# A transformer kernel on eight cores: barriers between its four stages replaced by waits for single buffers

### What is the reference?

```python
def _act_quant(x):
    scale = 127.0 / jnp.clip(jnp.max(jnp.abs(x), axis=-1, keepdims=True), 1e-05)
    xq = jnp.clip(jnp.round(x * scale), -128.0, 127.0) / scale
...
    gate = jax.nn.silu(_bitlinear(x, w_gate))
    up = _bitlinear(x, w_up)
    return _bitlinear(gate * up, w_down)
...
    x = x + _L0_attn_a_ref(_layernorm(x, axis=-1), ...)   # causal, 16 heads of 64
    x = x + _L0_ffn_ref(_layernorm(x, axis=-1), ...)      # 1024 -> 4096 -> 1024
    x = x + _L0_attn_b_ref(_layernorm(x, axis=-1), ...)   # not causal, with projection
    x = x + _L0_ffn_ref(_layernorm(x, axis=-1), ...)
```

### Which lines change?

The barriers go. `attn` on TensorE gets the dictionary `held` of the FFN before and waits for each pair of banks where it first writes them; `ffn` begins with `held` filled from the attention before. `HP` is turned by eight chunks, so that its first eight products lie where no late store reads, and VectorE waits for the stores at chunk 8. Two of the three `WGU` slots move to a place that lies free during attention; SyncE loads chunks 1 and 2 into them within the join, after the token loads and before the last eight stores, and waits for the last value matmul before chunk 3. The ring's count begins again in each FFN. The 24 fills go from VectorE to GpSimd: in attention A one behind each of the fetches 24 to 35, in attention B before the third weight load.

```diff
+            def attn(causal, held):
+                def clear(*banks):
+                    for i in banks:
+                        if i in held:
+                            name, v = held.pop(i)
+                            pe.wait_ge(S[name], v)
...
-                held = {6: ("fsb", 4 * f + 1)}
+                done = [("otEv", 32)] * 3 if f else [("exp", n.now("exp"))] * 3
+                held = dict(enumerate(done + [("norm", n.now("norm"))]))
+                for i in range(4, 8):
+                    held[i] = ("prX", NTT) if f else ("aread", n.now("slot"))
+                if not f:
+                    held[6] = ("fsb", 1)
...
-            attn(True)
-            barrier(pe, n)
-            ffn(0)
-            barrier(pe, n)
-            attn(False)
-            barrier(pe, n)
+            attn(True, {})
+            attn(False, ffn(0))
             ffn(1)
-            barrier(pe, n)
...
+    def H3(k):
+        return HP3[:, (k + 8) % NHT, :]
...
+                        if b == 0 and k == 8:
+                            dve.wait_ge(S["xst"], 256 * (f + 1))
-                        dve.tensor_tensor(H3[:, k, :], GU[FB["up", b, k]],
+                        dve.tensor_tensor(H3(k), GU[FB["up", b, k]],
...
-                    if t < 32 and t % 4 == 2:
-                        pad(1 + t // 16, t // 4 % 4)
...
+            def pad(f, g, step):
+                QA, QB, KA, KB = QK[g]
+                if step == 0:
+                    pool.wait_ge(S["lxh"], 16 * (f + 1))
+                    pool.memset(KB[0:64, :], 0.0).then_inc(S["pads"], 1)
+                elif step == 1:
+                    pool.memset(KA[64:65, :], 1.0).then_inc(S["pads"], 1)
+                elif step == 2:
+                    pool.memset(QB[0:64, :], 0.0).then_inc(S["pads"], 1)
+                else:
+                    pool.wait_ge(S["pads"], n.now("pads"))
+                    pool.memset(KB[0:1, :], 1.0).then_inc(S["pads"], 1)
+                n.up("pads")
...
                 fetch(i)
+                if 24 <= i < 36:
+                    pad(0, (i - 24) // 4, i % 4)
...
             weights_v(False)
+            for g in range(3):
+                for step in range(4):
+                    pad(1, g, step)
...
+            def load_gate_up(G, k):
+                K = G * NHT + k
+                slot, count = ring_gu(K)
+                if count > 1:
+                    sp.wait_ge(S["up"], max(K - 2, G // NBLK * NBLK * NHT))
+                sp.dma_start(WGU[slot][:, :], wgu_t[k].rearrange("p g i -> p (g i)")
+                             ).then_inc(S["wgu%d" % slot], 16)
...
                             for j in range(4):
                                 load_tokens(f, f * NBLK + 1, j)
-                sp.wait_ge(S["xst"], n.now("xst"))
+                            for k in (1, 2):
+                                load_gate_up(f * NBLK, k)
...
+                        if b == 0 and k == 3:
+                            sp.wait_ge(S["pv"], NPAIR * (len(b_tiles(True)) + f * len(b_tiles(False))))
+                        if b == 0 and k == 8:
+                            sp.wait_ge(S["xst"], n.now("xst"))
+                        if b or k > 2:
+                            load_gate_up(G, k)
```

More of the change, by code:

```diff
@@ L36 @@
 SEMS = (
-    "bar", "const", "gb",
+    "const", "gb",
     "wup0", "wup1", "wup2", "win0", "win1", "win2", "q_abs", "q_tot", "q_dn", "q_up", "q_all", "q_mean", "q_rcp",
@@ L312, in build_nc @@
     Vp = sb("Vp", [128, NTT * H * VW], BF16, at=P0)
-    OTB = [sb("OTB%d" % i, [128, D], BF16) for i in range(2)]
-    assert cur[0] <= P0 + 48 * 1024
+    G0AT = (cur[0] + 31) // 32 * 32
+    OTB = [sb("OTB0", [128, D], BF16, at=P0 + 44 * 1024)]
+    OTB.append(sb("OTB1", [128, D], BF16))
+    assert cur[0] <= P0 + 48 * 1024 and G0AT + 8 * 1024 <= P0 + 42 * 1024
     OQ = sb("OQ", [128, NTT * D], BF16, at=P0 + 48 * 1024)
@@ L343, in build_nc @@
     xT.append(sb("xT1", [128, NIC * 512], BF16))
-    WGU = [sb("WGU%d" % i, [128, 2 * D], BF16) for i in range(3)]
+    WGU2 = sb("WGU2", [128, 2 * D], BF16)
     WD = [sb("WD%d" % i, [128, 4 * 512], BF16) for i in range(3)]
-    xp = [sb("xp%d" % i, [128, D], F32) for i in range(4)]
+    assert cur[0] <= G0AT
+    WGU = [sb("WGU0", [128, 2 * D], BF16, at=G0AT)]
+    WGU += [sb("WGU1", [128, 2 * D], BF16), WGU2]
+    qi16 = sb("qi16", [128, D], I16)
+    xq = [stg, sb("xq1", [128, D], BF16)]
+    tgb = [sb("tgb0", [128, 512], F32)]
+    assert cur[0] <= P0 + 48 * 1024
+    xp = [sb("xp0", [128, D], F32, at=P0 + 48 * 1024)]
+    xp += [sb("xp%d" % i, [128, D], F32) for i in (1, 2, 3)]
     xr = [sb("xr%d" % i, [128, D], F32) for i in range(4)]
     xn = xnf
-    qi16 = sb("qi16", [128, D], I16)
-    xq = [stg, sb("xq1", [128, D], BF16)]
-    tgb = [sb("tgb%d" % i, [128, 512], F32) for i in range(2)]
+    assert cur[0] == offs["WQK"]
     sil = [sb("sil%d" % i, [128, 512], F32) for i in range(2)]
@@ L368, in build_nc @@
     hmx = sb("hmx", [128, 16], F32)
+    tgb.append(sb("tgb1", [128, 512], F32))
     ffn_end = cur[0]
@@ L426, in ring_gu @@
     def ring_gu(K):
-        return K - K // (NBLK * NHT) - 1
+        f, i = divmod(K, NBLK * NHT)
+        slot, turn = (i - 1) % 3, (i - 1) // 3
+        return slot, turn + 1 + f * len(range(slot, NBLK * NHT - 1, 3))
     def tokens(G, j):
@@ L461, in ready @@
         return j if r == 0 and 0 <= j < n else None
-    H3 = HP[:, :].rearrange("p (k t) -> p k t", k=NHT)
+    HP3 = HP[:, :].rearrange("p (k t) -> p k t", k=NHT)
+    def H3(k):
+        return HP3[:, (k + 8) % NHT, :]
     I3 = INT[:, :].rearrange("p (k t) -> p k t", k=NHT)
@@ L476, in build_nc @@
         blk = st.enter_context(nc.Block())
[L478 to L481, removed]
         def tensor_prog(pe):
@@ L519, in spread_tokens @@
                           skip_group_check=True).then_inc(S["fB"], 1)
-            def attn(causal):
+            def attn(causal, held):
[4 more added lines that the diff above has]
+                            pe.wait_ge(S[name], v)
                 tiles, (early, late) = b_tiles(causal), max_plan(causal)
@@ L536, in turn @@
                     pe.wait_ge(S["lxh"], 4 * G + 4)
+                    clear(0, 1)
                     for ic in range(NIC):
@@ L551, in values @@
                     if v == 0:
+                        clear(6, 7)
                         pe.wait_ge(S["wv"], 16 * (f + 1))
@@ L689, in project_first @@
                     if qn == 0:
+                        clear(2, 3)
                         pe.wait_ge(S["wqk0"], n.up("wqk0", 16))
@@ L727, in attn @@
                     if i == 0:
+                        clear(4, 5)
                         pe.wait_ge(S["lcp"], 32 * f + 32)
@@ L798, in gate_up @@
                     else:
-                        r = ring_gu(K)
-                        w = WGU[r % 3]
-                        pe.wait_ge(S["wgu%d" % (r % 3)], 16 * (r // 3 + 1))
+                        slot, count = ring_gu(K)
+                        w = WGU[slot]
+                        pe.wait_ge(S["wgu%d" % slot], 16 * count)
                     if k == 0:
@@ L875, in ffn @@
                 down(G0 + NBLK - 1, False)
+                return held
             pe.wait_ge(S["const"], 64)
-            attn(True)
-            barrier(pe, n)
-            ffn(0)
-            barrier(pe, n)
-            attn(False)
-            barrier(pe, n)
+            attn(True, {})
+            attn(False, ffn(0))
             ffn(1)
-            barrier(pe, n)
         def scalar_prog(act):
@@ L1087, in ffn @@
                             act.wait_ge(S["rmax"], K - 1)
-                        act.activation(hab[K % 2][:, :], H3[:, k, :], AF.Abs).then_inc(S["habs"], 1)
+                        act.activation(hab[K % 2][:, :], H3(k), AF.Abs).then_inc(S["habs"], 1)
                         if b == 1:
@@ L1105, in scalar_prog @@
             attn(True)
-            barrier(act, n)
             ffn(0)
-            barrier(act, n)
             attn(False)
-            barrier(act, n)
             ffn(1)
-            barrier(act, n)
         def vector_prog(dve):
@@ L1247, in attn @@
                 rep = NPAIR * f
[L1249 to L1262, removed]
                 def take(c, o, k):
@@ L1365, in attn @@
                 normalise(f, 3)
-                for step in range(4):
-                    pad(0, step)
                 take(0, 5, 6)
@@ L1473, in quantise @@
                         dve.wait_ge(S["qf"], K - 1)
-                    dve.tensor_tensor(h16[K % 2][:, :], H3[:, k, :], qs_bc[:, :], ALU.mult).then_inc(S["qi"], 1)
+                    dve.tensor_tensor(h16[K % 2][:, :], H3(k), qs_bc[:, :], ALU.mult).then_inc(S["qi"], 1)
                 def add_down(G, nn):
@@ L1542, in vector_prog @@
             attn(True)
-            barrier(dve, n)
             ffn(0)
-            barrier(dve, n)
             attn(False)
-            barrier(dve, n)
             ffn(1)
-            barrier(dve, n)
         def gpsimd_prog(pool):
```

(4 more changed lines are left out.)

### What did one profiled run look like?

The page is one execution under the profiler, slowest core; times in us unless marked ns, Lnnn a source line. Parts: engine busy times, 40 slices in busy tenths (PEclk is TensorE's granted clock), DMA queues, the critical chain, the costliest instruction groups (busy, mean ns, idle before and its releaser), DMA issues.

```text
span 3278.7 us, 62469 instructions; the slowest of 8 cores (3254.9 to 3278.7 us)
## 1 busy us (share of the span) xinstructions
PE 2906.1 (89%) x18848; PEld 1381.8 (42%) x18848; DVE 2122.5 (65%) x3072; ACT 1749.2 (53%) x3134; POOL 397.5 (12%) x248
## 2 busy tenths in 40 slices
PE   4878888886799999998788999999998999999998
PEld 2334444444344444443323444444444444444443
DVE  4565677776578565652478888888863568565642
ACT  4678666556345343331416878878876345443421
POOL 1111377773000000000000000000112000000000
PEclk8978889988899999999898999999989999999999
DMA  8555466684555464647200000000213355454645
GB/s 214 176 178 174 128 216 209 197 229 161 203 169 179 153 197 151 209 150 216 87 7 8 8 8 8 8 2 2 59 47 136 135 167 168 167 193 142 204 150 193
DMA packets 128013, 443.39 MB, mean 135 GB/s; under 512 B 15312, under 2 KB 15568, under 8 KB 127312
## 3 DMA queue, kind: packets, MB, share of 16 engines
q1 hardware_dynamic: 109072, 366.50, 33.9%
q0 software_dynamic: 18624, 72.88, 8.1%
HBM read 395.16 MB, written 58.72 MB: 138 GB/s over the span
## 4 chain that ended last, share of the span: by engine, by line
PE 58%; DVE 13%; ACT 10%; issue 10%; DMA 7%; DVEq 1%; SPq 0%; ACTq 0%; POOL 0%; POOLq 0%
PE PA L621 9%; PE PA L808 7%; PE PB L808 6%; PE PA L563 6%; PE PA L847 6%; PE PB L847 6%; PE PA L643 5%; PE PB L587 5%; ACT E L1037 4%; DVE mx L1291 4%; ACT sil L1084 3%; PE PB L556 2%; DVE rm L1467 2%; DVE tgb L1495 2%; PE PB L680 2%
## 5 line engine op out<-in xcount | busy, mean ns | idle before, releaser
L1037 ACT ACTIVATE E<-PA 128x512 bf16<-128x512 f32 (+3 forms) x1664 | 882.4, 576 | 337.0 <-PE PA L643 202.1
L1291 DVE TENSOR_REDUCE mx<-PB 128x2 f32<-128x1024 f32 (+3 forms) x787 | 895.1, 1157 | 253.1 <-PE PB L587 171.0
L643 PEld LDWEIGHTS PA<-Vp,E 128*128 128x128 bf16 x6272 | 362.8, 102 | 237.4 <-issue 101.1
L643 PE MATMUL PA<-Vp,E 128*128 128x65 bf16 x6272 | 420.9, 200 | 37.7 <-DVE OQ L1314 20.0
L621 PE MATMUL PA<-QA,KA 65*128 65x512 bf16 (+1 forms) x832 | 325.0, 411 | 54.3 <-ACT E L1037 41.3
L808 PE MATMUL PB<-xT,WGU 128*128 128x512 bf16 x1552 | 346.5, 380 | 13.0 <-ACT xT L944 6.4
L621 PE MATMUL PA<-QB,KB 128*128 128x512 bf16 (+1 forms) x832 | 297.8, 376 | 52.9 <-ACT E L1037 49.3
L808 PE MATMUL PA<-xT,WGU 128*128 128x512 bf16 x1520 | 339.5, 380 | 2.6 <-DVE tgb L1495 2.0
L587 PE MATMUL PB<-KA,QA 64*128 64x512 bf16 (+3 forms) x787 | 308.8, 392 | 33.3 <-DVE mx L1291 30.2
L563 PE MATMUL PA<-actT,WQK 128*128 128x512 bf16 x1024 | 311.6, 404 | 8.0 <-ACT QB L985 4.4
L587 PE MATMUL PB<-KB,QB 64*128 64x512 bf16 (+3 forms) x787 | 310.1, 394 | 0.0
(11 more groups left out here) (165 smaller groups left out, 3195.7 us busy)
## 6 DMA issues: line engine op xcount, KB each, us to landing
WGU<-wgu_t SPq DMA_DIRECT2D x254, 512.0 KB, 3.8
WD<-wd_t SPq DMA_DIRECT2D x128, 512.0 KB, 3.7
win<-wg POOLq DMA_DIRECT2D x35, 512.0 KB, 4.9
win<-wu POOLq DMA_DIRECT2D x32, 512.0 KB, 4.2
win<-wd POOLq DMA_DIRECT2D x32, 512.0 KB, 4.5
wgu_t<-wtr SPq DMA_DIRECT2D x64, 256.0 KB, 2.7
win<-wu SPq DMA_DIRECT2D x32, 512.0 KB, 4.7
win<-wd SPq DMA_DIRECT2D x32, 512.0 KB, 5.1
```

The costliest lines, as they stand in the source:

```text
L643: mm = pe.matmul(OV[:, j, 0:65], E[t % NE][:, j * 128:(j + 1) * 128], V4[:, kt, 2 * c + hl, 0:65], start=(kt == 0 and j == 0), stop=last, ...
L1037: act.activation(E[t % NE][:, c0:512], RB[bank_of["S", t]][:, c0:512], AF.Exp, scale=0.125).then_inc(S["exp"], 1)
L1291: dve.tensor_reduce(mx4[:, qt, :, ch], ps[:, :, 0:w], AXX, ALU.max).then_inc(S["aread"], 1)
```

### How long did it take before?

| | |
|---|---|
| time, median of 3 runs | 3287.56 us (3284.01 to 3351.26) |
| the profiled execution: its own time, its span | 3280.22 us, 3278.7 us |
| busy: PE, DVE, ACT, POOL | 2906.1, 2122.5, 1749.2, 397.5 us |
| chain of waits, by engine | PE 58%, DVE 13%, ACT 10%, issue 10%, DMA 7% |
| fills of constant rows on DVE | 24, each 1,765 ns, 12 in each attention |
| POOL's issues of weight fetches, 131 to 143 us | at 131.24, 134.03, 136.78, 137.90, 140.16, 142.71 us |
| first pair of FFN chunks, from 839.82 us, later pairs | 9.09 us, 6.91 us |
| attention B: statistics begin, normalised tokens complete, first value matmul | 1571.35, 1582.47, 1587.35 us |
| transfer of `WVb` | issued 1545.0, landed 16.9 us later |

### What happened to the run time?

Change in run time: -1.4%.

The changed kernel takes 0.9862 of the time before (95% interval 0.9843 to 0.9882): 45 us less than 3,286.57 us, about 3,241 us. The lowest of its six times is 3,238.62 us. Their plain median, 3,324.9 us, is no measure of the change, since in four of them one half of the cores ran at a lower clock and longer, and the comparison leaves such runs out.

What follows compares the result with a forecast made beforehand. TensorE was taken to set the pace on either side of each boundary and to idle there for SyncE's barrier; 8 + 18 + 4.6 + 4 - 5 = 30 us off gave 3,256 us, range 3,236 to 3,274 us.

Steps and rivals of the forecast that it cites:

- Second boundary: FFN 0 to attention B: TensorE starts at 1551.5, waits some 2 us for normalised tokens, the rest moves up: 18 us off.
- Third boundary: Attention B to FFN 1: the projection runs to its end, so the 4.6 us of TensorE idle time go.
- First boundary: Attention A to FFN 0: weights queue behind loads and last stores, chunk 3 starts near 844.4 instead of 852.4 us: 8 us off.
- Fills in attention B: Attention B: fills are about 7% of a chain of 65 us, so moving them to GpSimd is worth 4 us.
- Fills in attention A: Attention A: GpSimd must fit a fill of perhaps 2 us behind each of twelve `win` fetches: 5 us lost.
- The way to a slower kernel: Attention A: GpSimd fills of some 5 us delay fetches by 38 us; if the attention-to-FFN 0 gain also fails, about 3,299 us.

### Why was the prediction right, and which term was mis-sized?

The prediction was 3,256 us, 30 us or 1% down, with a range of 3,236 to 3,274; it came out 45 us or 1.4% down, near 3,241 us, inside the range and near its lower end. Its own terms, 8 + 18 + 4.6 + 4 - 5 = 29.6 us off the 3,287.56 us before, give 3,258 us; the forecast was 2 us lower than that. Two causes make the gain, and each was shown apart: TensorE no longer stands idle at barriers between the stages, and fills of constant rows no longer stand in VectorE's queue in attention B. Without the barriers, but with the fills of constant rows kept on VectorE, the kernel took 0.9927 of the time before (0.9891 to 0.9963), 24 us less, with an interval of 12 to 36. With both, 0.9862. With the barriers kept and only the fills moved, one profiled execution had a slowest span of 3,262.3 us, where it was 3,278.7. In the mean of the cores' spans the barriers' removal alone took off 23.7 us, the fills' move alone 13.8 and both together 36.4.

- **Second boundary, 18 us predicted.** The step said that tokens and value weights were already there, and that TensorE would resume after some 2 us of waiting for normalised tokens. Its idle time went from 20.3 to 2.2 us in the mean of the cores, and what followed took 1.2 us longer; the first value matmul came 19.2 us after the last matmul of the FFN instead of 36.7. This is the largest single gain of the barriers' removal. The step had two details wrong that cost nothing: on core 5 the first wait, 1.8 us, was for VectorE's last additions to the residual, and 1.0 us for normalised tokens came only later; the value weights landed 8 to 12 us after TensorE had ended the FFN, still ahead of the matmul that needs them.
- **Third boundary, 4.6 us predicted.** 4.9 us became 0.3.
- **First boundary, 8 us predicted of 28 idle.** The step said that transfers take the barrier's place. TensorE's 26.7 us of idle time went, and FFN 0 became 20.8 us longer, so 5.6 us were gained: chunk 1 waited 14 us and chunk 3 waited 7 us for weights on the profiled core 5. The arrival of chunk 3's weights was forecast well: 32.5 us after TensorE might begin, 33.4 measured on core 5, and chunk 3 started 6.2 us earlier than before the change in the mean of the cores. Two things made 8 too high. The profiled core that was read gains a little more there than the mean (its chunk 3 started 40.5 us after the last value matmul before the change, the mean 39.4), and the reckoning stopped at the start of chunk 3, which after its wait ran slowly (6.23 us instead of 3.6, granted clock 0.57) where before the change it ran at the full clock. From chunk 4 on 4.0 us were gained; the rest of the 5.6 came later in FFN 0, and the three other kernels with the same boundary gained 3.8 to 4.4 us by its end. With the weights of chunks 1 and 2 loaded behind the stores, the gain was gone (733.7 us from the last value matmul to the end of FFN 0, against 732.5 before and 726.9 changed). So the barrier's removal pays at this boundary only together with the two free slots.
- **Fills in attention B, 4 us predicted, 12.7 us measured: the mis-sized term.** The prediction priced eight fills in the loop by their own share of the chain of waits, 7% of 65 us. They are 8 x 1,765 ns = 14.1 us of VectorE by their rows, and 16.9 us with the idle time just before each; moving them took the first pair of heads from 112.7 to 100.0 us, with a spread of at most 0.3 us over the cores in either kernel, and to 100.0 us just as well with the barriers kept. The reductions and the issue time that stood behind the fills in the same chain fell too, from 21.0% and 18.4% to 6.1% and 11.4%. So a fill ahead of reductions that release TensorE cost most of its length, and not its share of the chain. Spread one in 16 steps instead of one in 4, the same eight fills still cost 8.5 us. With the fills packed, the matmuls also ran at a lower granted clock (0.68 and 0.77 over the first 60 us of the loop, against 0.85 and 1.00 without the fills); how much of the 12.7 us went that way is not separated.
- **Fills in attention A, 5 us lost predicted.** The step said that GpSimd's fills would hold up the weight fetches. They do, a little: a GpSimd fill took 1.8 us, near the 2 us assumed, and the twelve fetches with a fill behind each took 29.3 to 29.9 us in three kernels, against 27.6 to 28.2 in the four kernels whose fills stood on VectorE, so 1.7 us. The end of attention A lay at 812.0 to 821.3 us in the three and at 811.4 to 817.6 us in the four, and the kernel with only these fills moved back to VectorE took 0.9884 (0.9850 to 0.9918) of the time before, against 0.9862. What the fills cost at the end is lost in this scatter, so the 5 us are neither shown nor excluded; what is shown is 1.7.

The way to a slower kernel, a GpSimd fill of 5 us, did not come: the fills took 1,794 to 1,825 ns on GpSimd against 1,765 ns on VectorE. The Trainium skill, page "GPSIMD Engine Reference", section on engine selection, calls GpSimd roughly line-rate for operations with one input. A fill has none; that it is as quick here agrees with that as far as it goes.

The forecast's range held, but not because each size did: the fills in attention B were put 9 us too low, the first boundary 2 us too high, and the 5 us for the fills in attention A were not borne out. In means of the cores, the terms measured are 5.6 + 18.1 + 4.6 + 12.7 = 41.0 us. The rest of the two traces takes 4.6 us of that back: attention A was 9.9 us longer and the first part of attention B 1.2, FFN 1 was 1.6 shorter and attention B's loop behind its first pair 4.9, which gives the 36.4 us by which the mean span fell. The loop behind its first pair took 718 to 724 us over the seven kernels, whatever engine had the fills, so its 4.9 us are no part of the cause. That the times fell by 45 us (39 to 52 by the interval) and the mean span of one pair of profiled executions by 36 was not explained.

### What carries over to other kernels?

A barrier's idle time is the most that its removal can give. Look for what the next stage's first instructions load, where those loads stand in the queue, and what they wait behind: at one boundary here nearly all of it was gained (18 of 20 us), at another a fifth (6 of 27), and that only since two weight loads were put ahead of the stores.

Do not price an instruction by its own share of the chain of waits when it stands in the queue of an engine that releases the busiest one. Here eight fills with 7% of a chain of 65 us cost 12.7 us, most of the 14.1 us that they are long, and 8.5 us when spread out; the reductions queued behind them had the rest of the chain. On GpSimd, which had nothing to do then and filled as quickly, the same eight cost nothing that the traces show.

Compare stages over all cores and several kernels before a few microseconds in one profile are explained: one pair of heads took 100.0 us on every core, while the end of the first stage, in the mean of the cores, wandered by 10 us from kernel to kernel.

### What was not expected of the hardware?

- A `MEMSET` of 2,048 bf16 elements took 1,765 ns on VectorE for 64 partitions and for one alike, and 1,794 to 1,825 ns on GpSimd. By their starts GpSimd is the quicker: fills in a row start 1.75 to 1.92 us apart there, and 2.24 to 2.31 us apart on VectorE, where some 0.5 us of idle time stand before each. The Trainium skill, page "VectorE: DVE Perf Modes", section on zero memsets as uint32, says that a fill takes one cycle per element whatever the type. At the 0.96 GHz that the page gives for the engine this would be an estimated 2.13 us; the row has less, 1.77 us, and the measurement decides; with the idle time before it a fill among the reductions took 2.06 to 2.28 us of VectorE. The uint32 form that the page proposes for zeros was not tried here.
- One load of 512 KB landed after 17.6 us when eight stores, 4 MB in all, stood ahead of it in the same queue, against 3.8 us in the median.
- After 6.9 us of idle time TensorE's chunk of 16 matmuls took 6.23 us instead of 3.6, at a granted clock of 0.57, and in attention B the loop's granted clock stayed at 0.68 and 0.77 for 60 us while fills stood among the reductions, against 0.85 and then 1.00 without them.
